# A 512-step recurrence on one core: the chain's bias as the tanh's bias column, and one product in every slot

## The chip, the cores and the metric

One NeuronCore of a Trainium2 chip. The metric is device microseconds of one launch. The profiled execution is a separate one, read with the hardware profiler.

## What is computed

A block of two post-norm layers over x of 8 sequences, 512 positions and 128 channels, all in fp32. The first layer is a recurrence with a tanh, the second a gated feed-forward:

```
u  = x @ Wi.T + bi ;  sp = x @ Ws.T + bs
state = tanh(state @ A.T + u_t @ B.T) + sp_t        # 512 steps, one after another
y_t   = state @ C.T ;  attn = y @ Wo.T + bo
x1  = layernorm(x + attn)
ffn = (silu(x1 @ Wg.T) * (x1 @ Wu.T)) @ Wd.T        # Wg, Wu, Wd are integers / 127
out = layernorm(x1 + ffn)
```

## The kernel before

The 512 steps are cut into 32 blocks of 16 steps; a step has 8 columns (the batch), a block 128. The recurrence is rewritten so that the chain carries only h = tanh(z), with z_t = A h_(t-1) + (B Wi) x_t + (A Ws) x_(t-1) + a constant column, A bs + B bi. Everything but A h_(t-1) is put into a PSUM bank, `pre[parity]`, one block ahead, by three products of 128 columns: `pre_x`, `pre_prev_x` and `pre_bias`. `pre_bias` multiplies the 128x128 matrix `z_bias` by `row0` (ones in row 0, zeros below) and so adds the constant.

A step is then a short round trip: `chain_step` (TensorE, 8 columns, adds A h_(t-1) to its columns of `pre[parity]`), `chain_tanh` (ScalarE, 128x8 from PSUM to `h`, called with no bias), and back. While the tanh runs, TensorE has a slot for other work. In every slot it issues `keep_warm`, a product of zeros of 384 columns, and then, by a list written out in `period`, one of the block's other products; TensorE runs in program order, so the next `chain_step` stands behind them. The slots of a block are:

```
0 mix_h   1 pre_x   2 pre_prev_x   3 pre_bias   4 residual   5-7 down
8 turn_x1   9 mix_bias and mix_x   10-12 gate   13-15 up (beside a gate tanh each on ScalarE)
```

Slot 9 holds two products, every other one. `mix_ps` sums x + attn of a block: `mix_bias` (the folded output bias) and `mix_x` in slot 9, then `mix_h` in slot 0 of the next block, after which VectorE normalises it (`norm1`) and TensorE turns the result (`turn_x1` into the bank `x1T_ps`). There is one `mix_ps`. `mix_bias` is the first product into it, so it comes after `norm1` of the block before.

A helper, `mm`, cuts each product into four matmuls of 32 weight columns; line 228 stands for all of them, so products are told apart by their tiles.

Before block 0 the weights are folded: Wi·B and Ws·A on TensorE, copied by VectorE into `BWi_T` and `AWs_T`; the two bias columns are spread to 128 columns (`bi_wide`, `bs_wide`) and multiplied into `pre[0]`, and x of block 0 is added to all 128 columns before step 0. Further folds (z_bias, C·Wo, Ws·WoC, out_bias) run in the slots of block 0.

TensorE's program has blocks 0 to 3 in straight code, a loop of two blocks per pass over blocks 4 to 29, then blocks 30 and 31 in straight code and a tail. ScalarE queues `x` of blocks 0 and 1 and both integer weights (`wgu_int`, `wd_int`) as DMAs; SyncE queues `wc` (the chain's weights), `wo`, `bo` and the rest of x.

Of the kernel before, what the change touches and what calls it, by code (L numbers as in the profile page):

```python
# [26 lines left out]
STEPS = 16  # L27
# [11 lines left out]
COLS = 32  # L39


def post_ln_recurrent_block(nc, x_t, w_chain, w_out, bo_row, w_gate_up, w_down, out):
# [5 lines left out]
    with ctx:  # L48
# [6 lines left out]
        def sem(name):  # L55
# [3 lines left out]
        x_sb = sb("x_sb", [D, SEQ * BATCH])  # L59
# [5 lines left out]
        bo_sb = sb("bo_sb", [D, D])  # L65
# [8 lines left out]
        z_bias = sb("z_bias", [D, D])  # L74
        bs_wide, bi_wide = sb("bs_wide", [D, BLK]), sb("bi_wide", [D, BLK])
# [19 lines left out]
        mix_ps, x1T_ps, gate_ps, up_ps, down_ps = (  # L95
            bank(n) for n in ("mix_ps", "x1T_ps", "gate_ps", "up_ps", "down_ps"))
# [3 lines left out]

        last_gate = [pre[0], pre[1], gate_ps]
        last_up = [up_ps, x1T_ps, mix_ps]
# [30 lines left out]
        @block.sync  # L133
        def _(sp):
            sp.dma_start(wc[:], w_chain[:, :]).then_inc(wc_loaded, 16)
            sp.dma_start(wo[:], w_out[:, :]).then_inc(wo_loaded, 16)
            sp.wait_ge(bo_cleared, 1)
            sp.dma_start(bo_sb[0:1, :], bo_row[:, :]).then_inc(wo_loaded, 16)
            a, b = X_CHUNKS[1]
            sp.dma_start(x_sb[:, a:b], x_t[:, a:b]).then_inc(x_loaded[1], 16)  # L140

            def store(k, parity):
                sp.wait_ge(y_ready, k + 1)
                sp.dma_start(out[bass.ds(k * BLK, BLK), :], y[:, parity, :]).then_inc(y_stored[parity], 16)

            with nc.sync.Fori(0, NBLK // 2) as j:
                store(j * 2, 0)
                store(j * 2 + 1, 1)
            for parity in range(2):
                sp.wait_ge(y_stored[parity], 16 * (NBLK // 2))  # L150

        @block.gpsimd
        def _(pool):
# [9 lines left out]
            nc.gpsimd.memset(bo_sb[:], 0.0).then_inc(bo_cleared, 1)  # L163
# [17 lines left out]
            with nc.gpsimd.Fori(1, NBLK // 2) as j:  # L181
                copy_x(j * 2, 0)
                copy_x(j * 2 + 1, 1)


        @block.scalar
        def _(act):
            a, b = X_CHUNKS[0]
            act.dma_start(x_sb[:, a:b], x_t[:, a:b]).then_inc(x_loaded[0], 16)
            act.dma_start(wgu_int[:], w_gate_up[:, :]).then_inc(ffn_loaded, 16)  # L190
            act.dma_start(wd_int[:], w_down[:, :]).then_inc(ffn_loaded, 16)
# [12 lines left out]
            def period(k, parity, ffn=True):  # L204
                for i in range(STEPS):
# [4 lines left out]
            period(0, 0, ffn=False)  # L210
# [11 lines left out]
        def _(pe):  # L222
# [25 lines left out]
            def pre_bias(parity):  # L248
                mm(pre[parity][:, 0:BLK], z_bias[:], row0[:], start=False, stop=True)

# [3 lines left out]
            def mix_bias():  # L254
                mm(mix_ps[:, 0:D], row0[:], out_bias[:], start=True, stop=False)

            def mix_x(parity):
                mm(mix_ps[:, 0:D], x_blk[:, parity, BATCH:BATCH + BLK], mix_x_T[:], start=False,
                   stop=False).then_inc(x_blk_used, 1)

            def mix_h(parity):
                mm(mix_ps[:, 0:D], h[:, parity, :], WoC_T[:], start=False,
                   stop=True).then_inc(mix_ready, 1)

            def turn_x1(k, parity):

                pe.wait_ge(x1_ready, k + 1)
                mm(x1T_ps[:, 0:BLK], x1[:, parity, :], ident[:], start=True,
# [15 lines left out]
            def residual(k, first=False):  # L284

                if not first:
                    pe.wait_ge(y_ready, k)
                mm(down_ps[:, 0:D], x1_T[:], ident[:], start=True, stop=False)
# [8 lines left out]
            def period(k, parity, ffn_down=2, nxt=True):  # L297


                for i in range(STEPS):  # L300
                    chain_step(k, i, parity)
                    keep_warm(WARM)
                    if not ffn_down and 4 <= i < 8:
                        keep_warm(192)
                    if i == 0:
                        mix_h(1 - parity)
                    if i == 1 and nxt:
                        pre_x(k + 1, 1 - parity)
                    if i == 2 and nxt:
# [3 lines left out]
                    if i == 4 and ffn_down:  # L313
                        residual(k - 2, first=(ffn_down == 1))
                    if 5 <= i < 5 + HT and ffn_down:
# [3 lines left out]
                    if i == 9:  # L319
                        mix_bias()  # L320
                        mix_x(parity)
                    if 10 <= i < 10 + HT:
# [19 lines left out]
            mm(pre[0][:, 0:BLK], BWi_T, x_sb[:, 0:BLK], start=False, stop=False)  # L342
            pe.wait_ge(folded, 2)
            mm(pre[0][:, BATCH:BLK], AWs_T, x_sb[:, 0:BLK - BATCH], start=False,
               stop=True).then_inc(z_ready, 1)

            for i in range(1, STEPS):
                chain_step(0, i, 0)
                keep_warm(WARM // 2 if i in (11, 15) else WARM)
                if i in (6, 7, 10, 12, 13, 14):  # L350
                    keep_warm(192)
                if i == 1:
                    pre_x(1, 1)
                if i == 2:
                    pre_prev_x(1)
                if i == 3:
                    mm(mix_ps[:, 0:D], bs_wide[:], A_T, start=True, stop=False)
                if i == 4:
                    mm(mix_ps[:, 0:D], bi_wide[:], B_T, start=False, stop=True).then_inc(products, 1)
                if i == 5:  # L360
                    pe.wait_ge(wo_loaded, 32)
                    mm(gate_ps[:, 0:D], C, Wo_T, start=True, stop=True).then_inc(products, 1)
                if i == 8:
                    pe.wait_ge(consts_ready, 3)
                    pe.wait_ge(folded, 3)
                    pre_bias(1)
                if i == 9:
                    pe.wait_ge(folded, 4)
                    mm(up_ps[:, 0:D], Ws, WoC_T[:], start=True, stop=True).then_inc(products, 1)
                if i == 11:  # L370
                    mm(down_ps[:, 0:D], bs_wide[:], WoC_T[:], start=True, stop=False)
                    mm(down_ps[:, 0:D], row0[:], bo_sb[:], start=False, stop=True).then_inc(products, 1)
            pe.wait_ge(folded, 6)
            mix_bias()
            mix_x(0)

            pe.wait_ge(x_loaded[1], 16)
            pe.wait_ge(weights_ready, 2)
# [31 lines left out]
        def _(dve):  # L410
# [61 lines left out]
            def norm1(k, parity):  # L472
                dve.wait_ge(mix_ready, k + 1)
                v = mix_ps[:, 0:D]
                ln_out(x1[:, parity, :], v, 0, ln_root(0, ln_stats(v, 0)), x1_ready)

            def copy_x1T(k):
                dve.wait_ge(x1T_ready, k + 1)
                nc.vector.tensor_copy(x1_T[:], x1T_ps[:, 0:BLK]).then_inc(x1T_copied, 1)  # L479
# [37 lines left out]
            dve.wait_ge(consts_ready, 2)  # L517
            dve.wait_ge(wc_loaded, 16)
            nc.vector.tensor_scalar(bi_wide[:], ones[:], bi_col, None, ALU.mult).then_inc(wide_ready, 1)
            nc.vector.tensor_scalar(bs_wide[:], ones[:], bs_col, None, ALU.mult).then_inc(wide_ready, 1)  # L520
            dve.wait_ge(products, 1)
            nc.vector.tensor_copy(BWi_T, gate_ps[:, 0:D]).then_inc(folded, 1)
            dve.wait_ge(products, 2)
            nc.vector.tensor_copy(AWs_T, up_ps[:, 0:D]).then_inc(folded, 1)
            dve.wait_ge(products, 3)
            nc.vector.tensor_copy(z_bias[:], mix_ps[:, 0:D]).then_inc(folded, 1)
            dve.wait_ge(products, 4)
            nc.vector.tensor_copy(WoC_T[:], gate_ps[:, 0:D]).then_inc(folded, 1)
# [18 lines left out]
            copy_x1T(2)  # L547
# [21 lines left out]
            v = mix_ps[:, 0:D]  # L569
# [15 lines left out]
            copy_x1T(LAST)  # L585
# [40 lines left out]
```

## Time and profile before

| what | value |
|---|---|
| median of 3 runs | 309.22 us (308.72 to 309.39) |
| the profiled execution's own time | 308.92 us |
| its span | 307.2 us |
| TensorE busy (weight loads) | 297.0 us (192.8 us) |
| VectorE busy | 191.0 us |
| ScalarE busy | 108.4 us |
| granted TensorE clock | 1.00 |

The span runs from the first to the last recorded instruction. A busy TensorE is one with a matmul under way, and matmuls overlap, so its share says little about how much room it has.

### The profile page before, as it was taken

Reading aid. Unit: us, or ns where it says so; the run is one execution under the profiler, and the core shown is the slowest. Engines: PE = TensorE matmul, PEld = TensorE weight load, DVE = VectorE, ACT = ScalarE, POOL = GpSimd, SP = SyncE. Lnnn points to the kernel's source line nnn. Section 1 sums busy time; section 2 is a strip of 40 time slices with the busy share of each in tenths; the row PEclk is TensorE's granted clock in tenths of the full one; section 3 lists DMA queues with packets and bytes.
Section 4 is the critical chain, followed back from the end, with each engine's and each line's share of the span. In section 5 each row is a group of like instructions: output and inputs, shape, how many; then the busy total and the mean of one; then the engine's idle time right before and its main releaser. Section 6 shows DMA issues by size and latency. Waiting matters only on the chain.

```text
span 307.2 us, 24843 instructions
## 1 busy us (share of the span) xinstructions
PE 297.0 (97%) x10668; PEld 192.8 (63%) x10668; DVE 191.0 (62%) x815; ACT 108.4 (35%) x609; POOL 10.7 (3%) x40
## 2 busy tenths in 40 slices
PE   7899999999999999999999999999999999999993
PEld 4456666666666666666666666666666666666552
DVE  1234665667666666676667667666766766666675
ACT  1223333333333333333333333333333333333310
POOL 2000000000000000000000000000000000000000
PEclk9999999999999999999999999999999999999999
DMA  7300000000000000000000000000000000000000
GB/s 273 132 4 4 15 13 4 15 9 9 9 9 9 0 9 9 9 9 9 9 0 9 9 9 9 9 9 7 2 9 9 9 9 9 9 0 13 13 14 19
DMA packets 5499, 5.57 MB, mean 18 GB/s; under 512 B 609, under 2 KB 5090, under 8 KB 5346
## 3 DMA queue, kind: packets, MB, share of 16 engines
q1 hardware_dynamic: 5042, 4.46, 4.4%
q10 hardware_dynamic: 432, 0.72, 0.7%
q8 instruction: 22, 0.36, 0.5%
q14 instruction: 3, 0.02, 0.0%
HBM read 3.08 MB, written 2.10 MB: 17 GB/s over the span
## 4 chain that ended last, share of the span: by engine, by line
PE 94%; DVE 2%; issue 1%; DMA 1%; ACT 0%; DVEq 0%
PE warm_ps L228 30%; PE pre_even L228 16%; PE pre_odd L228 16%; PE down_ps L228 9%; PE gate_ps L228 7%; PE up_ps L228 7%; PE mix_ps L228 7%; PE x1T_ps L228 2%; DMA wc<-w_chain 1%; DVE rs L448 0%; ACT h L195 0%; DVE rs L455 0%; DVE stats L425 0%; DVE gt L486 0%; DVE mv L431 0%
## 5 line engine op out<-in xcount | busy, mean ns | idle before, releaser
L228 PE MATMUL warm_ps<-warm 128*32 128x384 bf16 (+3 forms) x2156 | 182.5, 325 | 1.3 <-DVE warm L515 1.3
L195 ACT ACTIVATE h<-pre_even 128x8 f32<-128x8 f32 x256 | 45.4, 177 | 95.2 <-PE pre_even L228 95.2
L195 ACT ACTIVATE h<-pre_odd 128x8 f32<-128x8 f32 x256 | 45.4, 177 | 89.8 <-PE pre_odd L228 89.8
L228 PEld LDWEIGHTS pre_even<-h,wc 128*32 128x32 f32 x2040 | 42.1, 108 | 43.5 <-ACT h L195 42.6
L228 PEld LDWEIGHTS pre_odd<-h,wc 128*32 128x32 f32 x2048 | 41.9, 108 | 42.8 <-ACT h L195 41.7
L228 PEld LDWEIGHTS warm_ps<-warm 128*32 128x32 bf16 x2156 | 63.7, 99 | 2.9 <-DVE warm L515 1.3
L228 PE MATMUL pre_even<-h,wc 128*32 128x8 f32 x2040 | 63.7, 186 | 1.4 <-issue 0.8
L228 PE MATMUL pre_odd<-h,wc 128*32 128x8 f32 x2048 | 63.7, 186 | 0.8 <-issue 0.3
L448 DVE SCALAR_TENSOR_TENSOR rs<-rs 128x1 f32<-128x1 f32 x192 | 42.1, 219 | 6.8
L486 DVE SCALAR_TENSOR_TENSOR gt<-th,gate_ps 128x384 f32<-128x384 f32 x31 | 17.2, 554 | 34.5 <-ACT th L201 34.5
L228 PE MATMUL down_ps<-wd,hid 128*32 128x128 f32 x768 | 37.7, 271 | 0.5 <-DVE hid L490 0.5
L228 PE MATMUL up_ps<-x_T,wgu 128*32 128x128 f32 x752 | 37.6, 271 | 0.0
L228 PE MATMUL gate_ps<-x_T,wgu 128*32 128x128 f32 x752 | 37.6, 271 | 0.0
L455 DVE SCALAR_TENSOR_TENSOR rs<-rs 128x1 f32<-128x1 f32 x192 | 30.5, 159 | 6.5
L479 DVE COPY x_T<-x1T_ps 128x128 f32<-128x128 f32 x32 | 9.3, 291 | 37.5 <-PE x1T_ps L228 37.5
L228 PEld LDWEIGHTS down_ps<-wd,hid 128*32 128x32 f32 x768 | 23.8, 107 | 3.6 <-DVE hid L490 0.8
L228 PEld LDWEIGHTS up_ps<-x_T,wgu 128*32 128x32 f32 x752 | 24.1, 108 | 3.1
L228 PEld LDWEIGHTS gate_ps<-x_T,wgu 128*32 128x32 f32 x752 | 24.0, 108 | 3.2
L201 ACT ACTIVATE th<-gate_ps 128x128 f32<-128x128 f32 x94 | 25.6, 272 | 0.0
L173 POOL COPY x_blk<-x_sb 128x136 f32 (+1 forms) x31 | 9.3, 300 | 260.3 <-PE mix_ps L228 260.3
L490 DVE TENSOR_TENSOR hid<-gt,up_ps 128x384 f32<-128x384 f32 x31 | 17.2, 554 | 1.1
L431 DVE BATCH_NORM_AGGREGATE mv<-stats 128x2 f32<-128x6 f32 x64 | 11.6, 182 | 6.0
(83 smaller groups left out, 251.2 us busy)
## 6 DMA issues: line engine op xcount, KB each, us to landing
out<-y SPq DMA_DIRECT2D x32, 64.0 KB, 1.5
x_sb<-x_t SPq DMA_DIRECT2D x1, 1920.0 KB, 8.8
wgu_int<-w_gate_up ACTq DMA_DIRECT2D x1, 384.0 KB, 4.3
wc<-w_chain SPq DMA_DIRECT2D x1, 257.0 KB, 3.4
wd_int<-w_down ACTq DMA_DIRECT2D x1, 192.0 KB, 4.3
x_sb<-x_t ACTq DMA_DIRECT2D x1, 128.0 KB, 3.6
wo<-w_out SPq DMA_DIRECT2D x1, 128.0 KB
bo_sb<-bo_row SPq DMA_DIRECT2D x1, 0.5 KB
```

Of the source, the lines that this page charges most:

```text
L173: nc.gpsimd.tensor_copy(x_blk[:, parity, :], x_sb[:, bass.ds(k * BLK - BATCH, BATCH + BLK)]).then_inc(x_blk_ready, 1)
L195: nc.scalar.activation(h[:, parity, i * BATCH:(i + 1) * BATCH], pre[parity][:, i * BATCH:(i + 1) * BATCH], TANH).then_inc(h_ready, 1)
L201: nc.scalar.activation(th[:, j, :], gate_ps[:, j * BLK:(j + 1) * BLK], TANH, scale=0.5).then_inc(th_ready, 1)
L228: last = nc.tensor.matmul(out[c:c + COLS, :], lhsT[:, c:c + COLS], rhs, start=start, stop=stop, skip_group_check=True)
L431: return signal(nc.vector.bn_aggr(mv[:, n, :], stats[:, n, :]))
L448: return signal(nc.vector.scalar_tensor_tensor(out=t, in0=r, scalar=nh, in1=r, op0=ALU.mult, op1=ALU.mult))
L455: return signal(nc.vector.scalar_tensor_tensor(out=r, in0=t, scalar=1.5, in1=r, op0=ALU.add, op1=ALU.mult))
L479: nc.vector.tensor_copy(x1_T[:], x1T_ps[:, 0:BLK]).then_inc(x1T_copied, 1)
L486: gated = signal(nc.vector.scalar_tensor_tensor(out=gt[:], in0=th[:], scalar=1.0, in1=tiles(gate_ps), op0=ALU.add, op1=ALU.mult))
L490: nc.vector.tensor_tensor(hid[:], gt[:], tiles(up_ps), ALU.mult).then_inc(hid_ready, 1)
```

## The change

- `chain_tanh` is called with a bias, `z_bias[:, 1:2]`, a column of 128x1 in SBUF; step 0 uses column 0. `z_bias` shrinks from 128x128 to 128x2. `pre_bias` is gone from every block, and with it `bi_wide`, `bs_wide` and their products.
- `mix_ps` and `x1T_ps` become two banks, `mix_bank`, used by the parity of the block, each with its mix in columns 0 to 127 and the turned x1 in columns 128 to 255. `mix_bias` moves from slot 9 to slot 3, where `pre_bias` was. Each slot then has one product.
- TensorE's blocks 2 to 31 are one loop of two blocks per pass. Block 31 thus also fills `pre` for a block 32 that is not there, from a stretch of zeros behind x. `y_ready` starts one higher, so that `residual` needs no special first case.
- Step 0 gets a product of its own 8 columns in a bank of its own, steps 1 to 3 their 24 columns in the other `pre` bank, and the rest of block 0 follows in slot 1. The folds in block 0's slots are moved so that each slot has at most one.
- SyncE waits for `wc` before it queues `wo`, `bo` and the rest of x, and it now also queues `wgu_int` and `wd_int`, behind x.

```diff
-        z_bias = sb("z_bias", [D, D])
-        bs_wide, bi_wide = sb("bs_wide", [D, BLK]), sb("bi_wide", [D, BLK])
+        z_bias = sb("z_bias", [D, 2])
...
+        mix_bank = [bank("mix_even"), bank("mix_odd")]
...
             sp.dma_start(wc[:], w_chain[:, :]).then_inc(wc_loaded, 16)
+            sp.wait_ge(wc_loaded, 16)
...
+            sp.dma_start(wgu_int[:], w_gate_up[:, :]).then_inc(ffn_loaded, 16)
+            sp.dma_start(wd_int[:], w_down[:, :]).then_inc(ffn_loaded, 16)
...
-            def chain_tanh(k, i, parity):
+            def chain_tanh(k, i, parity, bias=z_bias[:, 1:2]):
                 act.wait_ge(z_ready, k * STEPS + i + 1)
                 nc.scalar.activation(h[:, parity, i * BATCH:(i + 1) * BATCH],
-                                     pre[parity][:, i * BATCH:(i + 1) * BATCH],
-                                     TANH).then_inc(h_ready, 1)
+                                     z(k, i, parity), TANH, bias=bias).then_inc(h_ready, 1)
...
+            act.wait_ge(folded, 2)
+            chain_tanh(0, 0, 0, bias=z_bias[:, 0:1])
...
-                    if i == 3 and nxt:
-                        pre_bias(1 - parity)
+                    if i == 3:
+                        mix_bias(parity)
...
                     if i == 9:
-                        mix_bias()
                         mix_x(parity)
...
+            mm(down_ps[:, 0:1], B_T, bi_col, start=True, stop=False)
+            mm(down_ps[:, 1:2], B_T, bi_col, start=False, stop=False)
+            mm(down_ps[:, 1:2], A_T, bs_col, start=False, stop=True).then_inc(products, 1)
             mm(up_ps[:, 0:D], Ws, A_T, start=True, stop=True).then_inc(products, 1)
-            pe.wait_ge(wide_ready, 2)
-            mm(pre[0][:, 0:BLK], B_T, bi_wide[:], start=True, stop=False)
-            mm(pre[0][:, BATCH:BLK], A_T, bs_wide[:, 0:BLK - BATCH], start=False, stop=False)
...
+            mm(z(0, 0, 0), BWi_T, x_sb[:, 0:BATCH], start=True, stop=True).then_inc(z_ready, 1)
+            mm(pre[1][:, BATCH:HEAD], BWi_T, x_sb[:, BATCH:HEAD], start=True, stop=False)
+            mm(pre[0][:, HEAD:BLK], BWi_T, x_sb[:, HEAD:BLK], start=True, stop=False)
+            pe.wait_ge(folded, 3)
+            mm(pre[1][:, BATCH:HEAD], AWs_T, x_sb[:, 0:HEAD - BATCH], start=False, stop=True)
...
-            period(1, 1, ffn_down=0)
-            period(2, 0, ffn_down=1)
-            period(3, 1)
-            with nc.tensor.Fori(2, NBLK // 2 - 1) as j:
+            period(1, 1, down_job=False)
+            with nc.tensor.Fori(1, NBLK // 2) as j:
                 period(j * 2, 0)
                 period(j * 2 + 1, 1)
-            period(LAST - 1, 0)
-            period(LAST, 1, nxt=False)
```

## Rows read from the trace of the kernel before

**Rows 1.** The page: TensorE's busy line, and the chain that ended last, by engine.

```profile
PE 297.0 (97%) x10668; PEld 192.8 (63%) x10668; DVE 191.0 (62%) x815; ACT 108.4 (35%) x609; POOL 10.7 (3%) x40
...
PE 94%; DVE 2%; issue 1%; DMA 1%; ACT 0%; DVEq 0%
```

**Rows 2.** Timeline (start, length in us), slots 9 and 10 of block 30.

```profile
282.15 0.18 ACT L195 ACTIVATE h<-pre_even 128x8 f32<-128x8 f32 x1 [0.37 <-PE pre_even L228]
...
282.30 0.40 PE L228 MATMUL mix_ps<-mix_x_T,x_blk 128*32 128x128 f32 x8
...
282.52 0.23 PE L228 MATMUL pre_even<-h,wc 128*32 128x8 f32 x8
...
282.86 0.18 ACT L195 ACTIVATE h<-pre_even 128x8 f32<-128x8 f32 x1 [0.53 <-PE pre_even L228]
...
283.09 0.16 PEld L228 LDWEIGHTS pre_even<-h,wc 128*32 128x32 f32 x8 [0.22 <-ACT h L195]
...
283.20 0.22 DVE L448 SCALAR_TENSOR_TENSOR rs<-rs 128x1 f32<-128x1 f32 x1
...
283.40 0.18 ACT L195 ACTIVATE h<-pre_even 128x8 f32<-128x8 f32 x1 [0.37 <-PE pre_even L228]
283.45 0.16 DVE L455 SCALAR_TENSOR_TENSOR rs<-rs 128x1 f32<-128x1 f32 x1
```

**Rows 3.** Windows between first tanhs of blocks 0, 1, 2, 4, 5, 30: length, busy times.

```profile
7.07:17.01 9.94, 8.65 (x308) 5.17 (x312) 1.89 (x6) 2.84 (x17) 0.00 (x0) 1.00 0.31 130
17.01:26.43 9.42, 8.96 (x320) 5.34 (x316) 2.78 (x13) 3.34 (x19) 0.60 (x2) 1.00 0.02 5
26.43:35.70 9.27, 9.23 (x336) 6.11 (x332) 5.88 (x26) 3.35 (x20) 0.30 (x1) 1.00 0.04 11
...
44.58:54.65 10.07, 9.27 (x336) 6.18 (x332) 5.89 (x26) 3.34 (x20) 0.30 (x1) 1.00 0.05 12
54.65:63.79 9.14, 9.12 (x336) 6.06 (x332) 5.91 (x26) 3.34 (x19) 0.30 (x1) 1.00 0.04 10
...
277.25:286.13 8.88, 8.88 (x336) 5.75 (x332) 5.87 (x26) 3.33 (x19) 0.00 (x0) 1.00 0.04 12
```

**Rows 4.** Groups of instructions by line, ScalarE: busy us, mean ns, idle before.

```profile
L195 ACT ACTIVATE h<-pre_odd 128x8 f32<-128x8 f32 x256 | 45.4, 177 | 89.8 <-PE pre_odd L228 89.8
L195 ACT ACTIVATE h<-pre_even 128x8 f32<-128x8 f32 x256 | 45.4, 177 | 95.2 <-PE pre_even L228 95.2
L201 ACT ACTIVATE th<-gate_ps 128x128 f32<-128x128 f32 x94 | 25.6, 272 | 0.0
```

**Rows 5.** The same view, VectorE: instructions with and without a column operand.

```profile
L448 DVE SCALAR_TENSOR_TENSOR rs<-rs 128x1 f32<-128x1 f32 x192 | 42.1, 219 | 6.8
L455 DVE SCALAR_TENSOR_TENSOR rs<-rs 128x1 f32<-128x1 f32 x192 | 30.5, 159 | 6.5
...
L534 DVE TENSOR_SCALAR wgu<-wgu_int 128x768 f32<-128x768 int32 x1 | 0.6, 550 | 0.0
L536 DVE TENSOR_SCALAR wd<-wd_int 128x384 f32<-128x384 int32 x1 | 0.4, 352 | 0.0
L520 DVE TENSOR_SCALAR bs_wide<-ones,wc 128x128 f32<-128x128 f32 x1 | 0.3, 312 | 0.0
...
L519 DVE TENSOR_SCALAR bi_wide<-ones,wc 128x128 f32<-128x128 f32 x1 | 0.3, 287 | 3.1 <-DMA wc<-w_chain 3.1
```

**Rows 6.** Timeline of the start, TensorE, up to the first tanh.

```profile
2.89 1.05 PE L228 MATMUL warm_ps<-warm 128*32 128x496 bf16 x8
...
4.27 0.66 PE L228 MATMUL gate_ps<-wc 128*32 128x128 f32 x8 [0.33 <-DMA wc<-w_chain]
...
5.95 1.05 PE L228 MATMUL pre_even<-x_sb,prev_x_T 128*32 128x128 f32 x16
```

**Rows 7.** DMA issues: KB each, us from issue to landing.

```profile
x_sb<-x_t SPq DMA_DIRECT2D x1, 1920.0 KB, 8.8
wgu_int<-w_gate_up ACTq DMA_DIRECT2D x1, 384.0 KB, 4.3
```

More of the change, by code:

```diff
@@ L39 @@
 COLS = 32
+HEAD = 32
 def post_ln_recurrent_block(nc, x_t, w_chain, w_out, bo_row, w_gate_up, w_down, out):
@@ L94, in post_ln_recurrent_block, with mix, x1T, z @@
         pre = [bank("pre_even"), bank("pre_odd")]
-        mix_ps, x1T_ps, gate_ps, up_ps, down_ps = (
-            bank(n) for n in ("mix_ps", "x1T_ps", "gate_ps", "up_ps", "down_ps"))
+        mix_bank = [bank("mix_even"), bank("mix_odd")]
+        gate_ps, up_ps, down_ps = (bank(n) for n in ("gate_ps", "up_ps", "down_ps"))
         warm_ps = bank("warm_ps")
+        def mix(parity):
+            return mix_bank[parity][:, 0:D]
+        def x1T(parity):
+            return mix_bank[parity][:, D:D + BLK]
+        def z(k, i, parity):
+            at = i * BATCH
+            if isinstance(k, int) and k == 0 and i == 0:
+                return mix_bank[0][:, 0:BATCH]
+            if isinstance(k, int) and k == 0 and at < HEAD:
+                return pre[1][:, at:at + BATCH]
+            return pre[parity][:, at:at + BATCH]
         last_gate = [pre[0], pre[1], gate_ps]
-        last_up = [up_ps, x1T_ps, mix_ps]
+        last_up = [up_ps, mix_bank[0], mix_bank[1]]
         wc_loaded, wo_loaded, ffn_loaded = sem("wc_loaded"), sem("wo_loaded"), sem("ffn_loaded")
@@ L183, in _ @@
                 copy_x(j * 2 + 1, 1)
+            copy_x(NBLK, 0)
         @block.scalar
@@ L202, in gate_tanh, with period @@
                                      scale=0.5).then_inc(th_ready, 1)
-            def period(k, parity, ffn=True):
-                for i in range(STEPS):
+            def period(k, parity, ffn=True, first=0):
+                for i in range(first, STEPS):
                     chain_tanh(k, i, parity)
@@ L208, in period @@
                         gate_tanh(k - 1, i - 13)
-            period(0, 0, ffn=False)
+            act.wait_ge(folded, 2)
+            chain_tanh(0, 0, 0, bias=z_bias[:, 0:1])
+            period(0, 0, ffn=False, first=1)
             period(1, 1)
@@ L236, in chain_step @@
                 pe.wait_ge(h_ready, k * STEPS + i)
-                mm(pre[parity][:, at:at + BATCH], A_T, rhs, start=False,
+                mm(z(k, i, parity), A_T, rhs, start=False,
                    stop=True).then_inc(z_ready, 1)
@@ L246, in pre_prev_x, with mix_bias @@
                 mm(pre[parity][:, 0:BLK], AWs_T, x_blk[:, parity, 0:BLK], start=False, stop=False)
-            def pre_bias(parity):
-                mm(pre[parity][:, 0:BLK], z_bias[:], row0[:], start=False, stop=True)
             def keep_warm(columns):
                 mm(warm_ps[:, 0:columns], warm[:, 0:128], warm[:, 0:columns], start=True, stop=True)
-            def mix_bias():
-                mm(mix_ps[:, 0:D], row0[:], out_bias[:], start=True, stop=False)
+            def mix_bias(parity):
+                mm(mix(parity), row0[:], out_bias[:], start=True, stop=False)
             def mix_x(parity):
-                mm(mix_ps[:, 0:D], x_blk[:, parity, BATCH:BATCH + BLK], mix_x_T[:], start=False,
+                mm(mix(parity), x_blk[:, parity, BATCH:BATCH + BLK], mix_x_T[:], start=False,
                    stop=False).then_inc(x_blk_used, 1)
             def mix_h(parity):
-                mm(mix_ps[:, 0:D], h[:, parity, :], WoC_T[:], start=False,
+                mm(mix(parity), h[:, parity, :], WoC_T[:], start=False,
                    stop=True).then_inc(mix_ready, 1)
@@ L267, in turn_x1 @@
                 pe.wait_ge(x1_ready, k + 1)
-                mm(x1T_ps[:, 0:BLK], x1[:, parity, :], ident[:], start=True,
+                mm(x1T(parity), x1[:, parity, :], ident[:], start=True,
                    stop=True).then_inc(x1T_ready, 1)
@@ L282, in up, with residual @@
                     last.then_inc(up_ready, 1)
-            def residual(k, first=False):
-                if not first:
-                    pe.wait_ge(y_ready, k)
+            def residual(k):
+                pe.wait_ge(y_ready, k + 1)
                 mm(down_ps[:, 0:D], x1_T[:], ident[:], start=True, stop=False)
@@ L302, in period @@
                     keep_warm(WARM)
-                    if not ffn_down and 4 <= i < 8:
+                    if not down_job and 4 <= i < 8:
                         keep_warm(192)
@@ L306, in period @@
                         mix_h(1 - parity)
-                    if i == 1 and nxt:
+                    if i == 1:
                         pre_x(k + 1, 1 - parity)
-                    if i == 2 and nxt:
+                    if i == 2:
                         pre_prev_x(1 - parity)
-                    if i == 3 and nxt:
-                        pre_bias(1 - parity)
-                    if i == 4 and ffn_down:
-                        residual(k - 2, first=(ffn_down == 1))
-                    if 5 <= i < 5 + HT and ffn_down:
+                    if i == 3:
+                        mix_bias(parity)
+                    if i == 4 and down_job:
+                        residual(k - 2)
+                    if 5 <= i < 5 + HT and down_job:
                         down(k - 2, i - 5)
@@ L319, in period @@
                     if i == 9:
-                        mix_bias()
                         mix_x(parity)
+                    if i == 10 and not down_job:
+                        pe.wait_ge(weights_ready, 2)
                     if 10 <= i < 10 + HT:
@@ L363, in _ @@
                 if i == 8:
[L364 to L367, printed above, removed]
                     pe.wait_ge(folded, 4)
                     mm(up_ps[:, 0:D], Ws, WoC_T[:], start=True, stop=True).then_inc(products, 1)
+                if i == 9:
+                    nc.tensor.matmul(down_ps[0:1, 0:D], bs_col, WoC_T[:], start=True, stop=True,
+                                     skip_group_check=True).then_inc(products, 1)
                 if i == 11:
[L371 to L378, printed above, removed]
-            period(1, 1, ffn_down=0)
-            period(2, 0, ffn_down=1)
-            period(3, 1)
-            with nc.tensor.Fori(2, NBLK // 2 - 1) as j:
+                    pe.wait_ge(folded, 6)
+                    mix_bias(0)
+                if i == 13:
+                    mix_x(0)
+            period(1, 1, down_job=False)
+            with nc.tensor.Fori(1, NBLK // 2) as j:
                 period(j * 2, 0)
                 period(j * 2 + 1, 1)
-            period(LAST - 1, 0)
-            period(LAST, 1, nxt=False)
             pe.wait_ge(h_ready, SEQ)
@@ L473, in norm1, with copy_x1T @@
                 dve.wait_ge(mix_ready, k + 1)
-                v = mix_ps[:, 0:D]
+                v = mix(parity)
                 ln_out(x1[:, parity, :], v, 0, ln_root(0, ln_stats(v, 0)), x1_ready)
-            def copy_x1T(k):
+            def copy_x1T(k, parity):
                 dve.wait_ge(x1T_ready, k + 1)
-                nc.vector.tensor_copy(x1_T[:], x1T_ps[:, 0:BLK]).then_inc(x1T_copied, 1)
+                nc.vector.tensor_copy(x1_T[:], x1T(parity)).then_inc(x1T_copied, 1)
             def tiles(ps):
@@ L523, in _ @@
             dve.wait_ge(products, 2)
+            nc.vector.tensor_copy(z_bias[:], down_ps[:, 0:2]).then_inc(folded, 1)
+            dve.wait_ge(products, 3)
             nc.vector.tensor_copy(AWs_T, up_ps[:, 0:D]).then_inc(folded, 1)
-            dve.wait_ge(products, 3)
-            nc.vector.tensor_copy(z_bias[:], mix_ps[:, 0:D]).then_inc(folded, 1)
+            dve.sem_inc(y_ready, 1)
             dve.wait_ge(products, 4)
             nc.vector.tensor_copy(WoC_T[:], gate_ps[:, 0:D]).then_inc(folded, 1)
+            dve.wait_ge(consts_ready, 4)
             dve.wait_ge(products, 5)
@@ L539, in _ @@
             norm1(0, 0)
-            copy_x1T(0)
+            copy_x1T(0, 0)
             hidden(0)
             norm1(1, 1)
-            copy_x1T(1)
+            copy_x1T(1, 1)
             norm2(0, 0)
@@ L546, in _ @@
             norm1(2, 0)
-            copy_x1T(2)
+            copy_x1T(2, 0)
             norm2(1, 1)
@@ L568, in _ @@
             dve.wait_ge(mix_ready, LAST + 1)
-            v = mix_ps[:, 0:D]
+            v = mix(1)
             first = ln_guess(0, ln_half(0, ln_moments(0, ln_stats(v, 0))))
```

49 lines of the change are left out of this document (19 added, 30 removed).

## The prediction

> **What bounds the kernel now.** I read the page first, then the timeline of a few slots late in the run, then the lengths of the blocks, and last the groups of instructions that resemble what the change adds. The page puts 97% of the span under a busy TensorE, and the chain of waits gives TensorE 94% [rows 1]. That is not the whole truth. In the timeline of slots 9 and 10 the tanhs start at 282.15, 282.86 and 283.40: the slot with two products takes 0.71 us, the next, with one, 0.54 [rows 2]. In the long slot ScalarE idles 0.53 us before its tanh, in the short one 0.37. In the short one the weight load of the chain's matmul at 283.09 waits for ScalarE, 0.22 us after the last load; in the long one the chain's matmul at 282.52 stands right behind the second product of 282.30. So a slot with one product is bound by the round trip: a tanh of 0.18 us, 0.05 to TensorE, the 8-column product and the way back. Only slot 9 is bound by TensorE's work. ScalarE counts 35% busy [rows 1], yet every nanosecond of its 512 chain tanhs lies on the path.
>
> An undisturbed block takes 8.88 us [rows 3]. Less one slot of 0.71 that leaves 15 slots of 0.545 us. Slot 9 costs 0.163 us more than the others. Blocks 1, 2, 4 and 5 are longer than 8.88 by 0.54, 0.39, 1.19 and 0.26 us [rows 3]; these are early blocks whose code runs for the first time (4 and 5 are the loop's first pass). Block 30, first-time code too but late, shows none of it.
>
> **Slot 9.** `mix_bias` takes the place of `pre_bias` in slot 3, and slot 9 keeps one product. The number of products in slot 3 stays. 31 blocks have such a slot: 31 x 0.163 = 5.05 us less. The cover is the round trip that every one-product slot already shows. Counted so, slot 9 falls to 0.545 and then pays for a longer round trip like every slot. The second mix bank is needed for it, since `norm1` still reads the old mix in slot 3; I cost it at nothing, the same products and copies being made. The 16 `pre_bias` matmuls a block are replaced, not removed, in time. Block 0 has two such slots, with halved warm products; its 9.94 us exceed 16 x 0.545 by 1.22, most of it a first-time stall. I take 0.17 for the two slots (bounds 0 and 2 x 0.163).
>
> **The tanh's bias column.** Every chain tanh, 512 in a row, gets an operand of 128x1 to read from SBUF, and ScalarE waits for nothing while it could read it early: the tanh is released by the chain's matmul and has its whole cost behind that. No instruction of ScalarE in this trace has such a column, so I bound the price by VectorE, which has the same kind of operand. The square of the Newton step (line 448) takes its scalar from a column, the improving step (line 455) has a constant: same operation, same shapes, 219 against 159 ns, so 60 ns [rows 5]. This is on a dependent path too: line 455 starts 0.25 us after line 448 [rows 2]. A second pair: the casts with constants take 550 ns for 768 and 352 for 384 elements, so 0.516 ns each and 352 - 256 x 0.516 = 220 for 128; the spreads of 128 elements with a column take 287 and 312, so 67 and 92 ns more [rows 5]. The bounds are 60 and 92. A gain is excluded, since the instruction gains an operand and loses none. Nothing at all would need the read to hide in the wait, the faster rival below.
>
> For the value I go by ScalarE's own rows. 8 elements take 177 ns, 128 take 272 [rows 4], so 0.79 ns each and 171 ns that don't depend on size. These hold one read and one write. A column is one more read: half of 171, 85 ns, which lies inside the bounds. 512 x 0.085 = 43.5 us (30.7 and 47.1 at the bounds). The slot becomes 0.545 + 0.085 = 0.63 us, above the 0.27 + 0.22 that TensorE needs; the gate tanh of 272 ns in slots 13 to 15 still fits in ScalarE's idle 0.37 us.
>
> The ScalarE rows take 177 and 272 ns for a call without a bias [rows 4]. The Trainium skill, "ScalarE: Activation LUTs", What ACT_TABLE_LOAD costs, has about 186 ns plus 0.833 ns an element for an ACTIVATE with immediate scale and bias, and 93 ns more for each 128x1 pointer operand; the first agrees with those rows to some 20 ns, the second no run here shows yet. By that price the sum below would be an estimated 349.9 us in place of 345.8.
>
> **The start.** The first product starts at 4.27, 0.33 us after the last warm product ended, waiting for `wc`; the groups after it are 0.42 us apart ((5.95 - 4.27) / 4), and the first tanh is at 7.07 [rows 3, 6]. Before, six groups precede it. After, there are Wi·B, three products of one column, Ws·A and 8 columns of x. `wc` shares the queues with less, so I let it land by the end of the warm products: 0.3 gained. A one-column product costs its weight loads; between nothing and 0.42 I take 0.2. First tanh: 3.94 + 0.42 + 0.6 + 0.42 + 0.4 = 5.8. But step 1 needs three more partial products (about 0.7 us) in front of its own, so its tanh is at some 6.5, where it was 0.54 after 7.07, at 7.61. I take 1.0 us gained (bounds 0 and 1.6).
>
> **The loads that move.** The rest of x and the integer weights are queued behind `wc`, and the weights behind x, which took 8.8 us to land, the weights 4.3 [rows 7]. Queued at 5 to 6 us they land by about 15. Block 1 needs x for block 2 in its slot 1, after 17 us even with a short slot, and the weights in slot 10, after 21: both hidden, at nothing. If not, TensorE stands in block 1 for the difference, about 1 us. SyncE's wait holds up only these loads; its stores come later.
>
> **The loop.** Block 2's first-time stall (0.39) falls into the loop's first pass, which had its own. I take 0.39 saved; bounds: a loss of 1.2 (a stall like that of block 4 while x loads) and a gain of 2.0 (longer slots hide them). Block 31's needless `pre` products stand in one-product slots, at nothing. The tail has the same products.
>
> **The sum**, against the profiled execution's 308.92: -5.05 (slot 9), -0.17 (block 0), -1.0 (start), -0.39 (loop), which is -6.6, or 302.3 without the column; with it +43.5, 345.8. The median was 0.30 above the profiled execution, so 346.
>
> **Rivals.**
> - The column is free (faster). ScalarE idles 0.37 us before a tanh, 185 us over all 512 [rows 2, 4]; if it reads the column in that wait, the tanh stays 177 ns, and the kernel takes 302.6. It decides below 6.6 / 512 = 13 ns a tanh. Against it: VectorE's lines 448 and 455 wait for one another as well, and there the column is paid all the same. Chance 0.16, and 0.01 for a price near 13 ns.
> - The column costs and slot 9 gives nothing back, because the mix products weren't what held the chain: 346 + 5 = 351. Against it, the chain's matmul stands right behind the second mix product [rows 2]. Chance 0.05.
> - TensorE, idle some 85 ns more in every slot, loses its clock. Products of 128 columns were 0.42 us apart in the start and take 0.22 later [rows 2, 6], though the granted clock reads 1.00 (2.4 GHz) for the run and in every block [rows 3]. Chain and warm product need 0.71 - 2 x 0.22 = 0.27 us of a slot now; at the early pace a slot is 2 x 0.27 + 0.42 = 0.96, and the time 302.3 + 512 x (0.96 - 0.545) = 515 us. Against it, the rows of block 1, with four slots that hold little, keep 0.54 us a step outside the stall [rows 3]. Chance 0.03.
> - The column costs, slot 9 gives back: 346, chance 0.75.
>
> **Range and chances.** Low: 60 ns, 0.6 more at the start and 2.0 from the stalls, 333.0 - 2.6 + 0.3 = 331. High: 92 ns gives 349.4, plus the start's 1.0, the 0.39 and 1.2 lost, and 0.3: 352, with the slot 9 rival at its value 353. So 331 to 353 holds 0.80. Differences within 0.2% (0.6 us) can't be told from no change: slower 0.83, same 0.01, faster 0.16.
>
> **What would show it.** Chain tanhs of 237 to 270 ns where they were 177; slots of 0.60 to 0.64 us, all alike, slot 9 included; a block of about 10.1 us; weight loads of the chain waiting longer for ScalarE; the first tanh near 5.8. The prediction is wrong if the tanh's length or the slot stays: then the column was read ahead. If the tanh's recorded length stays and the slot grows, the read lies ahead of what is recorded, and the time still holds.

## The result

The changed kernel takes 346.62 us (346.32 to 346.89, 4 runs) against 309.29 us: 1.121 times as long, interval 1.119 to 1.123. Forecast: 346, 331 to 353.

Its page: busy times, the chain that ended last by engine, and groups of instructions (out<-in, count, busy us, mean ns, idle before). Helpers have moved: line 213 is the chain tanh, 218 the gate tanh, 247 every product.

```profile
PE 335.0 (97%) x10438; PEld 181.6 (53%) x10438; DVE 190.6 (55%) x813; ACT 154.6 (45%) x609; POOL 11.2 (3%) x42
...
PE 95%; DVE 2%; ACT 2%; issue 1%; DVEq 0%; ACTq 0%
...
L213 ACT ACTIVATE h<-pre_odd,z_bias 128x8 f32<-128x8 f32 x259 | 69.3, 268 | 87.5 <-PE pre_odd L247 87.5
L213 ACT ACTIVATE h<-pre_even,z_bias 128x8 f32<-128x8 f32 x252 | 67.5, 268 | 85.3 <-PE pre_even L247 85.3
L247 PEld LDWEIGHTS pre_odd<-h,wc 128*32 128x32 f32 x2072 | 40.7, 108 | 69.2 <-ACT h L213 69.2
...
L218 ACT ACTIVATE th<-gate_ps 128x128 f32<-128x128 f32 x94 | 25.3, 269 | 0.0
```

TensorE's share is what it was [rows 1], and again says little. The reader is to see the mean of the chain tanh: 268 ns where it was 177 [rows 4], while the gate tanh, which has no column, stays at 269. TensorE's chain waits longer for ScalarE: its weight loads of `pre_odd` alone idle 69.2 us, where the kernel before had 42.8:

```profile
L228 PEld LDWEIGHTS pre_odd<-h,wc 128*32 128x32 f32 x2048 | 41.9, 108 | 42.8 <-ACT h L195 41.7
```

Two slots of block 29, timeline of the changed kernel:

```profile
302.18 0.16 PEld L247 LDWEIGHTS pre_odd<-h,wc 128*32 128x32 f32 x8 [0.26 <-ACT h L213]
...
302.50 0.27 ACT L213 ACTIVATE h<-pre_odd,z_bias 128x8 f32<-128x8 f32 x1 [0.37 <-PE pre_odd L247]
...
302.82 0.16 PEld L247 LDWEIGHTS pre_odd<-h,wc 128*32 128x32 f32 x8 [0.26 <-ACT h L213]
...
303.14 0.27 ACT L213 ACTIVATE h<-pre_odd,z_bias 128x8 f32<-128x8 f32 x1 [0.37 <-PE pre_odd L247]
```

The tanhs are 0.64 us apart where one-product slots were 0.54 [rows 2]. ScalarE idles 0.37 us before each, exactly as before: nothing of the column's price hides in that wait. Windows from first tanh to first tanh, blocks 0, 1, 2, 4, 5 and 30 (length, busy us of TensorE, its weight loads, VectorE, ScalarE and GpSimd with counts, granted clock, busy share of the DMA engines, GB/s):

```profile
6.71:16.89 10.18, 8.91 (x278) 4.41 (x282) 1.69 (x5) 4.29 (x17) 0.30 (x1) 1.00 0.57 230
16.89:27.07 10.18, 9.67 (x312) 4.95 (x308) 2.81 (x13) 4.79 (x20) 0.30 (x1) 1.00 0.01 3
27.07:37.24 10.17, 10.17 (x328) 5.54 (x324) 5.87 (x26) 4.78 (x19) 0.30 (x1) 1.00 0.04 10
47.42:57.60 10.18, 10.18 (x328) 5.55 (x324) 5.89 (x26) 4.79 (x20) 0.30 (x1) 1.00 0.02 6
57.60:67.78 10.18, 10.18 (x328) 5.52 (x324) 5.89 (x26) 4.79 (x20) 0.30 (x1) 1.00 0.02 6
312.04:322.22 10.18, 10.18 (x328) 5.55 (x324) 5.89 (x26) 4.78 (x19) 0.30 (x1) 1.00 0.02 6
```

Every block is 16 x 0.636 us. Slot 9 no longer stands out, and the early blocks no longer have the stalls of [rows 3]. The start, timeline:

```profile
5.05 0.25 PE L247 MATMUL mix_even<-x_sb,prev_x_T 128*32 128x8 f32 x8
...
5.41 1.28 ACT L213 ACT_TABLE_LOAD   x1 [5.41 <-PE mix_even L247]
...
6.71 0.27 ACT L213 ACTIVATE h<-mix_even,z_bias 128x8 f32<-128x8 f32 x1
7.03 0.16 PEld L247 LDWEIGHTS pre_odd<-h,wc 128*32 128x32 f32 x8 [1.25 <-ACT h L213]
```

Step 0's product is there by 5.3, but the first tanh starts at 6.71: the load of ScalarE's table, 1.28 us, starts only when the bias column and the product are both there. In the kernel before, whose first tanh waits for the product alone, the load ran long before that tanh at 7.07:

```profile
2.23 1.28 ACT L195 ACT_TABLE_LOAD   x1 [2.23 <-issue]
```

### The profile page after: what moved, and what is told of

Its sections match the earlier page's. It is cut to its first block, busy times and chain, and to the rows that moved or that the text cites. A ratio compares the mean times of both kernels' runs of the same rounds, so it can differ in the third digit from the quotient of the medians.

```text
span 344.6 us, 24446 instructions
## 1 busy us (share of the span) xinstructions
PE 335.0 (97%) x10438; PEld 181.6 (53%) x10438; DVE 190.6 (55%) x813; ACT 154.6 (45%) x609; POOL 11.2 (3%) x42
## 3 DMA queue, kind: packets, MB, share of 16 engines
q1 hardware_dynamic: 5330, 5.05, 4.5%
## 4 chain that ended last, share of the span: by engine, by line
PE 95%; DVE 2%; ACT 2%; issue 1%; DVEq 0%; ACTq 0%
PE warm_ps L247 27%; PE pre_odd L247 20%; PE pre_even L247 20%; PE down_ps L247 8%; PE gate_ps L247 6%; PE up_ps L247 6%; PE mix_even L247 4%; PE mix_odd L247 4%; ACT h L213 1%; ACT L213 0%; DVE rs L453 0%; DVE rs L460 0%; DVE stats L430 0%; DVE gt L491 0%; DVE mv L436 0%
## 5 line engine op out<-in xcount | busy, mean ns | idle before, releaser
L213 ACT ACTIVATE h<-pre_odd,z_bias 128x8 f32<-128x8 f32 x259 | 69.3, 268 | 87.5 <-PE pre_odd L247 87.5
L213 ACT ACTIVATE h<-pre_even,z_bias 128x8 f32<-128x8 f32 x252 | 67.5, 268 | 85.3 <-PE pre_even L247 85.3
L247 PEld LDWEIGHTS pre_odd<-h,wc 128*32 128x32 f32 x2072 | 40.7, 108 | 69.2 <-ACT h L213 69.2
L247 PEld LDWEIGHTS pre_even<-h,wc 128*32 128x32 f32 x2016 | 39.7, 108 | 66.0 <-ACT h L213 66.0
L247 PE MATMUL pre_odd<-h,wc 128*32 128x8 f32 x2072 | 64.4, 186 | 2.0 <-ACT h L213 1.4
L247 PE MATMUL pre_even<-h,wc 128*32 128x8 f32 x2016 | 62.6, 186 | 0.6
L247 PE MATMUL gate_ps<-x_T,wgu 128*32 128x128 f32 x752 | 37.6, 271 | 0.0
L247 PE MATMUL up_ps<-x_T,wgu 128*32 128x128 f32 x752 | 37.6, 271 | 0.0
L484 DVE COPY x_T<-mix_even 128x128 f32<-128x128 f32 x16 | 4.7, 292 | 30.2 <-PE mix_even L247 30.2
L484 DVE COPY x_T<-mix_odd 128x128 f32<-128x128 f32 x16 | 4.7, 292 | 27.8 <-PE mix_odd L247 27.8
```

What stands on the lines that cost most here:

```text
L247: last = nc.tensor.matmul(out[c:c + COLS, :], lhsT[:, c:c + COLS], rhs, start=start, stop=stop, skip_group_check=True)
L484: nc.vector.tensor_copy(x1_T[:], x1T(parity)).then_inc(x1T_copied, 1)
```

## The experiments

Times are medians beside the kernel before on the same chip, ratios with their 95% interval.

**The column alone, on the kernel before.**

```diff
+            zero_col = nc.const_aps.tensor(0.0, [D, 1], fp32)
...
-                                     TANH).then_inc(h_ready, 1)
+                                     TANH, bias=zero_col).then_inc(h_ready, 1)
```

> The kernel before with one edit: every chain tanh gets a bias column of zeros; all products, slots, loads and loops stay. Theory (the column is one more read on the path): the tanh takes 268 ns as in the changed kernel, a one-product slot 0.636 us, 512 x 0.091 = 46.6 us more, and slot 9 grows less than the others, from 0.71 to about 0.71 (TensorE's two products fill it as before), so 31 x 0.09 = 2.8 us of that fall away: 309.2 + 46.6 - 2.8 = 353. Rival (the longer tanh comes from the new banks or the new order, not from the column): 309. On the first-time stalls, 3.4 us before: if the longer slots hide them, blocks 1 to 5 are all as long as block 30 and the time is near 350; if the shorter straight code or the later loads removed them, they stay and it is 353.

349.19 us against 309.23, ratio 1.129 (1.127 to 1.131). Groups by line, and windows of blocks 0, 1, 4 and 30:

```profile
L197 ACT ACTIVATE h<-pre_even,const-float32-0.0 128x8 f32<-128x8 f32 x256 | 68.4, 267 | 91.2 <-PE pre_even L230 91.2
...
6.22:17.34 11.12, 9.34 (x308) 5.13 (x312) 1.90 (x6) 4.27 (x16) 0.02 (x1) 1.00 0.33 138
17.34:27.59 10.25, 9.70 (x320) 5.16 (x316) 2.79 (x13) 4.77 (x19) 0.58 (x2) 1.00 0.02 5
...
48.09:58.34 10.25, 10.21 (x336) 5.82 (x332) 5.88 (x26) 4.77 (x20) 0.30 (x1) 1.00 0.04 11
...
314.57:324.82 10.25, 10.21 (x336) 5.72 (x332) 5.88 (x26) 4.77 (x20) 0.00 (x0) 1.00 0.04 11
```

The column by itself makes the tanh 267 ns. A block is 10.25, that is 15 x 0.636 + 0.71: slot 9, bound by TensorE, pays nothing. The other 481 slots (512 less one in each of blocks 1 to 31) pay 0.091 each: 43.8 us. Blocks 1, 2, 4 and 5 have no stall left, 2.4 us less than before, with the code, the loop and the loads of before: the longer slots hide these stalls. Block 0 keeps one (11.12 against about 10.3), some 0.2 shorter than before. The first tanh, at 6.22, came 0.85 us earlier than in the profile of before without any edit there, so starts differ by that much from one execution to another. The column less the stalls of blocks 1 to 5, the start and block 0's difference: 43.8 - 2.4 - 0.9 - 0.2 = 40.3, measured 40.0.

**The change without the column.**

```diff
-                                     z(k, i, parity), TANH, bias=bias).then_inc(h_ready, 1)
+                                     z(k, i, parity), TANH).then_inc(h_ready, 1)
```

> The changed kernel with one edit: the chain tanhs are called without the bias column (the constant A bs + B bi is left out of the chain, nothing else). Theory: tanh 177 ns, all slots 0.545 us, 346.6 - 46.6 = 300.0 if no first-time stall comes back, up to 303.4 if all 3.4 us of them come back because the slots are short again. Rival (bank order or slots make the tanh long): 346.

This kernel leaves the constant out of the chain, so 302.71 us, ratio 0.979 (0.977 to 0.981), is not the time of the whole computation. The tanh is back at 177 ns. Windows of blocks 0 to 4:

```profile
6.73:16.70 9.97, 8.19 (x278) 4.39 (x282) 1.68 (x5) 2.84 (x16) 0.30 (x1) 1.00 0.58 237
16.70:25.43 8.73, 8.59 (x312) 4.97 (x308) 2.79 (x13) 3.34 (x20) 0.30 (x1) 1.00 0.02 4
25.43:34.87 9.44, 9.32 (x328) 5.98 (x324) 6.25 (x26) 3.33 (x19) 0.30 (x1) 1.00 0.04 11
34.87:43.86 8.99, 8.99 (x328) 5.77 (x324) 5.67 (x26) 3.34 (x20) 0.30 (x1) 1.00 0.04 10
43.86:52.58 8.72, 8.72 (x328) 5.55 (x324) 5.83 (x26) 3.33 (x19) 0.30 (x1) 1.00 0.02 4
```

Blocks without a stall take 8.72 = 16 x 0.545: the 0.16 of slot 9 is gone. With the short slots the stalls are back: 1.25 in block 0, 0.71 and 0.26 in blocks 2 and 3, 2.2 us where the kernel before had 3.4.

**Two columns.** The scale as a column of ones, beside the bias.

```diff
-                                     z(k, i, parity), TANH, bias=bias).then_inc(h_ready, 1)
+                                     z(k, i, parity), TANH, bias=bias, scale=one_col).then_inc(h_ready, 1)
```

> The changed kernel with a second column: the chain tanhs also take their scale from a column of ones. Theory (each column is a read of its own, one after the other): tanh 268 + 91 = 359 ns, slot 0.727 us, 346.6 + 46.6 = 393 us. Rival (columns are read together, or the price is that of another form of the instruction): tanh 268 ns, 346.6 us.

393.41 us, ratio 1.272 (1.270 to 1.275). The group of the chain tanhs:

```profile
L215 ACT ACTIVATE h<-pre_odd,z_bias,const-float32-1.0 128x8 f32<-128x8 f32 x259 | 92.7, 358 | 87.8 <-PE pre_odd L249 87.8
```

177, 268, 358: each column has a price of its own, 91 and 90 ns. All of it is on the path: the time is 46.8 us above the changed kernel's, and 512 x 0.091 is 46.6.

**The table load earlier.**

```diff
+            act.wait_ge(warm_ready, 1)
+            nc.scalar.activation(early[:], warm[:, 0:1], TANH)
             act.wait_ge(folded, 2)
```

> The changed kernel with a tanh of one column of zeros ahead of ScalarE's first wait, so that the table load does not stand behind that wait. Theory (the table load of 1.28 us at 5.41 holds the first tanh): first tanh near 5.4 in place of 6.71, step 1 near 6.05 in place of 7.34, 346.6 - 1.3 = 345.3 us. Rival (step 1 waits for its products on TensorE in any case): first tanh earlier, second not, 346.5 us.

347.14 us, ratio 1.123 (1.121 to 1.125): nothing gained. The timeline has the first tanh earlier as the theory says, the second too, and then a stall:

```profile
5.55 0.27 ACT L214 ACTIVATE h<-mix_even,z_bias 128x8 f32<-128x8 f32 x1 [2.82 <-PE mix_even L250]
6.19 0.27 ACT L214 ACTIVATE h<-pre_odd,z_bias 128x8 f32<-128x8 f32 x1 [0.37 <-PE pre_odd L250]
...
11.17 0.26 PE L250 MATMUL warm_ps<-warm 128*32 128x192 bf16 x1 [0.97 <-issue]
```

TensorE waits 0.97 us in the middle of block 0 for nothing that this view names, at a point that the changed kernel reaches 1.15 us later, without a wait. Both theories missed it. I took it for TensorE's own code coming late while x is loaded; the next runs test that.

**Slot 9 without zeros, on the kernel before.**

```diff
-                    keep_warm(WARM)
+                    if i != 9:
+                        keep_warm(WARM)
```

> The kernel before with one edit: in slot 9 of blocks 1 to 31, which has two products, the product of zeros is left out. Theory (slot 9 is bound by TensorE's work alone, 0.27 + 2 x 0.22 us): without the 0.16 us of the zeros it is 0.55 us like the others, 31 x 0.16 = 5.0 us less, 304.2 us, without a second mix bank, a bias column or a new order. Rival (without the zeros in that slot TensorE loses its pace, or slot 9 waits for something else): 309 or more.

304.50 us, ratio 0.988 (0.985 to 0.991). The tanhs of slots 9 and 10 of block 8 and the one after, timeline:

```profile
85.23 0.18 ACT L195 ACTIVATE h<-pre_even 128x8 f32<-128x8 f32 x1 [0.37 <-PE pre_even L228]
85.78 0.18 ACT L195 ACTIVATE h<-pre_even 128x8 f32<-128x8 f32 x1 [0.37 <-PE pre_even L228]
86.33 0.18 ACT L195 ACTIVATE h<-pre_even 128x8 f32<-128x8 f32 x1 [0.37 <-PE pre_even L228]
```

Slot 9 takes 0.55 us, where it took 0.71 [rows 2], and TensorE keeps its pace. What one product per slot gives in slot 9 is reached here with one line, without a second mix bank.

**Products in place of the column.** The changed kernel with a row `z_row`, made in block 0, as `pre_bias` in slot 3; steps 0 to 3 keep the column. It also has the early table load, and fewer products of zeros in block 0.

```diff
+                more = {"bias": bias} if isinstance(k, int) and k == 0 and i * BATCH < HEAD else {}
...
+                    if i != 9:
+                        keep_warm(WARM)
...
                     if i == 3:
-                        mix_bias(parity)
+                        pre_bias(1 - parity)
...
                     if i == 9:
+                        mix_bias(parity)
                         mix_x(parity)
```

> The changed kernel with the constant brought back as a product in slot 3 (a row computed in block 0), mix_bias back in slot 9 beside mix_x, no zeros in slot 9, the bias column for steps 0 to 3 alone, and the early table load. All of the reference is computed. Theory: the 302.7 us of the changed kernel without the column, +0.36 for four columns, -1.2 for the table load unless the early stall takes it back, so 301.9 to 303.1. Rival (two products in slot 9 without zeros still cost): up to 308.

303.76 us, ratio 0.984 (0.982 to 0.986): 0.7 above the range expected. The windows below say where.

**x in three parts**, on that kernel.

```diff
-X_CHUNKS = [(0, 2 * BLK), (2 * BLK, SEQ * BATCH)]
+X_CHUNKS = [(0, 2 * BLK), (2 * BLK, 8 * BLK), (8 * BLK, SEQ * BATCH)]
...
+            store(0, 0)
+            store(1, 1)
+            a, b = X_CHUNKS[2]
+            sp.dma_start(x_sb[:, a:b], x_t[:, a:b]).then_inc(x_loaded[2], 16)
```

> As the run before it, with x loaded in three parts: the last 24 blocks' share (1.5 MB) is queued only after block 1 has been stored. Theory (the first-time stalls are TensorE's code waiting behind the load of x): the stall of some 1 us in block 0 and the 1 us or so in blocks 2 and 3 go away, 2 us less than the run before it. Rival (the code simply comes too late for short slots, load or no load): the same stalls, the same time.

300.97 us, ratio 0.975 (0.973 to 0.977), 2.8 less than the run before it and the fastest here. Windows of blocks 0, 2, 3 and 4 with x in two parts, then in three:

```profile
5.57:15.93 10.36, 9.27 (x302) 5.51 (x298) 2.09 (x7) 3.19 (x17) 0.30 (x1) 1.00 0.67 250
...
24.78:35.10 10.32, 9.39 (x332) 6.16 (x328) 5.88 (x26) 3.34 (x19) 0.30 (x1) 1.00 0.04 10
35.10:44.95 9.85, 9.04 (x332) 5.88 (x328) 5.94 (x26) 3.35 (x20) 0.30 (x1) 1.00 0.05 12
44.95:53.67 8.72, 8.72 (x332) 5.64 (x328) 5.83 (x26) 3.33 (x19) 0.30 (x1) 1.00 0.00 0
```

```profile
5.56:15.46 9.90, 9.62 (x302) 5.63 (x298) 2.01 (x7) 3.19 (x16) 0.30 (x1) 1.00 0.35 104
...
24.19:33.18 8.99, 8.93 (x332) 5.83 (x328) 5.88 (x26) 3.34 (x19) 0.30 (x1) 1.00 0.04 12
33.18:42.75 9.57, 9.04 (x332) 5.87 (x328) 5.93 (x26) 3.34 (x19) 0.30 (x1) 1.00 0.05 13
42.75:51.48 8.73, 8.73 (x332) 5.65 (x328) 5.84 (x26) 3.34 (x19) 0.30 (x1) 1.00 0.50 180
```

In blocks 2 and 3, the loop's first pass, the stalls shrink from 1.60 and 1.13 over 8.72 to 0.27 and 0.85 but don't go. The 2.8 us are clear of the runs' spread, so the split helps; how it would do so in these blocks is not shown, since neither run has the load of x under way there (10 to 13 GB/s), and the change without the column had only 0.71 and 0.26 with x in two parts. What makes block 0 long with x in three parts is mostly its slot 1 (1.25 us between tanhs), where the row of the constant is made on TensorE; with x in two parts it took 1.12 there. In block 4 the late part of x arrives at 180 GB/s and costs nothing.

**The same split on the kernel before.**

> The kernel before with the same split of x and nothing else. If the load of x holds the code back, the stalls of block 0 to 5, 1.06 and 2.38 us, go away: 305.8 us. If only what runs while x loads is held back, the block 0 stall goes and those of blocks 1 to 5 stay: 308.2. If the load has nothing to do with it: 309.2.

310.66 us, ratio 1.005 (1.003 to 1.007): none of the three. Windows of blocks 0, 3, 4 and 5, the timeline inside block 4, and two windows of it:

```profile
6.71:15.60 8.89, 8.39 (x308) 5.03 (x312) 1.90 (x6) 2.84 (x17) 0.00 (x0) 1.00 0.02 4
...
33.81:42.91 9.10, 9.10 (x336) 5.93 (x332) 5.89 (x26) 3.34 (x19) 0.30 (x1) 1.00 0.05 14
42.91:56.15 13.24, 10.39 (x336) 7.19 (x332) 6.03 (x26) 3.34 (x19) 0.30 (x1) 0.87 0.37 127
56.15:65.54 9.39, 9.28 (x336) 6.10 (x332) 5.93 (x26) 3.34 (x20) 0.30 (x1) 1.00 0.04 11
```

```profile
50.13 0.21 PE L236 MATMUL pre_even<-h,wc 128*32 128x8 f32 x3 [2.79 <-issue]
```

```profile
46.00:48.00 2.00, 1.34 (x49) 0.83 (x44) 0.52 (x2) 0.35 (x2) 0.00 (x0) 1.00 0.88 371
...
52.00:54.00 2.00, 2.00 (x60) 1.56 (x56) 1.74 (x8) 0.44 (x3) 0.30 (x1) 0.51 0.00 0
```

Block 0's stall is gone: 8.89, where it was 9.94 [rows 3]. But the late part of x, queued after block 1's store at 41.9, is on its way at 371 GB/s just while block 4, the loop's first pass, runs code for the first time, and TensorE stands 2.79 us. The same load in the same place in the kernel above finds a loop whose first pass is over, and costs nothing. So a wait of this size follows the pair, a large load and code that runs for the first time; smaller ones come without the load.

**The changed kernel again, and with both edits of its start.**

> The changed kernel, unaltered, on one chip with the next run and in a second profiled execution. 346.6 us. Its first profile had no stall in block 0, that of the early table load had one of 0.9 us at the same place. If the stall comes and goes by how far TensorE is when the load of x ends, this profile may show it, and the spread of the times is some 0.9 us.

> The changed kernel with the early table load and x in three parts, the last queued after block 1's store. Theory (the 1.2 us of the early first tanh were taken back by the stall while x loads): no stall in block 0, 1.2 to 2 us less than the changed kernel beside it, 345 us. Rival (the early start is not on the path): as the changed kernel.

346.80 us (346.74 to 347.00), ratio 1.122 (1.119 to 1.126), and 345.39 (345.01 to 346.06), ratio 1.118 (1.115 to 1.121), on one chip: 1.4 us less. Block 0 of each:

```profile
6.82:17.52 10.70, 9.62 (x278) 5.07 (x282) 1.68 (x5) 4.28 (x16) 0.30 (x1) 1.00 0.53 216
```

```profile
5.37:15.54 10.17, 9.15 (x294) 4.56 (x290) 1.70 (x6) 4.27 (x16) 0.30 (x1) 1.00 0.34 104
```

The second profile of the changed kernel has no stall in block 0 either; its first slots are slower instead, 0.68 to 0.83 us, and its times spread by 0.3 us, not 0.9. With both edits the first tanh is at 5.37 in place of 6.82, 1.45 earlier, and block 0 has no stall: with the smaller load the early table load is worth about what it gains at the first tanh. What x in three parts does to the changed kernel by itself was not run.

## Why the prediction was right, point by point

| term | forecast | measured |
|---|---|---|
| the column, 512 tanhs | +43.5 (85 ns) | +46.6 (91 ns) |
| slot 9, 31 times | -5.05 | -5.05, no long slot left |
| block 0's two slots | -0.17 | -0.17, not told apart from its stall |
| start | -1.0 | -0.36 (6.71 - 7.07) |
| stalls of blocks 1 to 5 | -0.39 | -2.38 |
| stall of block 0 | 0 | -1.06 |
| sum | 36.9 | 37.6; the spans differ by 37.4 |

**What bounds the kernel.** Right: the round trip does, and only slot 9 was TensorE's. Added to the kernel before, the column lengthens every slot but that one, and taking zeros out of slot 9 alone gave 4.4 us.

**The column.** The mechanism was right and shown three ways: added alone, taken out alone, doubled. The size was 6 ns short: half of ScalarE's fixed time was a guess, and the chip is at the upper bound taken from VectorE. The Trainium skill, "ScalarE: Activation LUTs", What ACT_TABLE_LOAD costs, gives 93 ns for each 128x1 pointer operand. The traces agree, with 91 and 90. The estimate by that figure lies above the measured time, since the stalls went too. The faster rival, a column read in the wait, falls: ScalarE idles 0.37 us before the tanh with no, one or two columns.

**Slot 9** came out as summed: 302.71 without the column, where the working had 302.3 and 0.3. That match is better than its terms deserve: there too the start gained less than forecast (0.34 where the working had 1.0) and the stalls lost more (1.2 where it had 0.39).

**The start** was mis-sized. The products were ready sooner than the 5.8 worked out, but the working left out the table load, which ran at 2.23 in the kernel before and at 5.41 behind the second wait that the change puts in front of the first tanh. Nor can the -0.36 be told from no gain: the first tanh came at 7.07, 6.22, 7.39 and 6.71 in the four profiles with the start of the kernel before, and at 6.71 to 6.82 in the four with the changed start and no early table load. **The stalls** were mis-sized the other way, within the bound that the range took in ("longer slots hide them"); the column on the kernel before shows that it was the longer slots. These two and the column's 3.1 us nearly cancel, so the hit on 346 owes something to luck; the sign and the size of the main term do not. The 353 at the top of the range was not worked out: the rival it names has 351 as its value.

**The loads that move**, the loop and the second mix bank cost nothing, as forecast. **TensorE's pace** held once the start was over, so the clock rival falls.

**What TensorE waits for in the stalls.** The working called it a first-time stall without a cause. The page counts DMA packets of instructions:

```profile
q8 instruction: 22, 0.36, 0.5%
```

```profile
q8 instruction: 11, 0.18, 0.2%
```

The first line is the kernel before, the second the changed one; the packets have 16 KB each, and the packed trace has their times. They come some 4 us apart up to the last one of the loop's first pass, at 61.3 and 45.4 us, and not again until 277.5 and 334.5, when the code behind the loop is due. So they are TensorE's code. In the stalls of block 0 and of a loop's first pass, TensorE went on 1.2 to 1.5 us after the end of such a packet. With the early table load the packet ended at 9.71, and TensorE, standing since 10.20, went on at 11.17, 1.46 later. In the changed kernel the packet ended at 9.65, and TensorE came to that point only at some 11.35, so it found its code there; that is why the early start gained nothing. In the 2.79 us of the kernel before with x in three parts, TensorE went on 1.28 us after the packet. This packet started 6.6 us after the one before it, where they are otherwise 3.3 to 4.6 us apart, and the late part of x was moving from 43.2 to 48.3. In the run where the same load cost nothing, it moved from 43.3 to 48.5, and no packet started between 41.0 and 289.7.

Open: that the load itself holds the packet back is inferred from these times. Why packets come too late in the loop's first pass with no load under way isn't shown; with slots of 0.64 us they come in time there.

## What to carry to other kernels

On a serial chain, price an operand by the engine's whole extra latency times the length of the chain: 91 ns times 512 outweighed a product per block that had cost nothing, since it stood in idle time. Before rearranging banks and products to balance slots, see what else stands in the long slot: leaving the product of zeros out of slot 9 of the kernel before gave 4.4 us, most of what the larger change gives without its column (6.5). Queue a large load for a time when the loops already run code that they have run before.

## What the runs showed of the hardware

- A per-partition column costs ScalarE 91 ns on a 177 ns tanh, 90 for the second; on VectorE 60 ns [rows 5]. On ScalarE none of it is hidden in the 0.37 us that it waits.
- With a 1.5 MB load under way at 371 GB/s, TensorE stood 2.79 us in code that it ran for the first time, until 1.28 us after a late packet of code. After that its granted clock was 0.51 (the level of 1.2 GHz) in the next stretch shown, and the slots there took some 0.8 us. The Trainium skill, "Runtime: NRT & Kernel Launch", Instruction fetch mechanics, has it that the sequencer fetches the next block of code while it runs the current one, at a cost mostly hidden. Here that held in block 30 of the kernel before, first-time code without a stall (8.88 us [rows 3]), and not in early blocks, least of all beside a large load.
- The load of ScalarE's table (1.28 us) ran at 2.23 us where the first tanh had one wait, ahead of that wait's end, and at 5.41 where a second wait stands in front. One early tanh moves it to 1.24 us.
- TensorE's pace in the first 11 us differs between executions: block 0 took 10.70 us in the second profile of the changed kernel and 10.18 in the first, with no stall in either. The trace's record of the granted clock (1.00, the level of 2.4 GHz) begins at 10.79 us in the second and at 4.87 in the first; which level TensorE had before that, no record says. With two columns the granted clock fell to 0.50 (the level of 1.2 GHz) from 8.97 to 12.38 us, after three slots of 0.73 us, and block 0 took 12.00 us where the blocks behind it took 11.64.
